# Attention layer: VectorE takes the lower parts of the projected rows before the mask of tile 6, at the turn from one batch to the next

## The edit

In VectorE's unit, at tile step 4 of a unit that takes over a batch, the two `take_h` now stand ahead of `mask(v, 6)`; before, they stood behind it. Nothing else differs, and the programs of the other engines are the same.

```diff
             def unit(v, first=False, last=False, out_unit=False, h_batch=None, prev_out=None, next_out=None, back=()):
                 for t in range(T):
+                    if t == 4 and h_batch is not None:
+                        take_h(h_batch, 0)
+                        take_h(h_batch, 1)
                     if t < 6:
                         mask(v, t + 2)
                     elif not last:
...
                         mask(v + 1, t - 6)
 
-                    if t == 4 and h_batch is not None:
-                        take_h(h_batch, 0)
-                        take_h(h_batch, 1)
                     early = {0: any(t_back == 0 for t_back, b in back), 4: any(t_back == 4 for t_back, b in back)}
```

## The program it belongs to

```python
def gat_layer(x, graph, W, b):
    h = x @ W
    s = jnp.einsum('bnd,bmd->bnm', h, h) * graph
    s = jnp.where(s == 0.0, NEG_INF, s)
    a = jax.nn.softmax(s, axis=2)
    return jnp.einsum('bnm,bmd->bnd', a, h) + b
heads = jax.vmap(lambda W, b: gat_layer(flow_x, graph, W, b))(Wh, bh)
cat = jnp.moveaxis(heads, 0, 2).reshape(B, N, H * D)
x = jax.nn.leaky_relu(cat, negative_slope=0.01)
out = gat_layer(x, graph, W_out, b_out)
return jax.nn.leaky_relu(out, negative_slope=0.01)
```

## Baseline

| what | value |
|---|---|
| median of three runs | 2208.67 us (2205.35 to 2208.78) |
| profiled execution, its own time | 2210.83 us |
| span of that profile | 2208.9 us |
| granted TensorE clock, mean of the span | 0.961 |
| PE busy | 1939.6 us (88%) |
| ACT busy | 1551.6 us (70%) |
| DVE busy | 1516.3 us (69%) |
| POOL busy | 1377.8 us (62%) |
| PE share of the chain that ended last | 71% |
| DVE share of that chain | 9% |

### One profiled run, no edit

One profiled execution on the slowest core, in us unless ns is written; L12 is line 12 of the kernel. 1 busy time (PEld: TensorE's weight loads), 2 busy tenths in 40 slices (PEclk: granted clock), 3 DMA queues, 4 the chain that ended last, 5 costly groups with the idle time before them and its releaser, 6 DMA issues.

```text
span 2208.9 us, 38559 instructions
## 1 busy us (share of the span) xinstructions
PE 1939.6 (88%) x9575; PEld 966.1 (44%) x9582; DVE 1516.3 (69%) x2686; ACT 1551.6 (70%) x2406; POOL 1377.8 (62%) x817
## 2 busy tenths in 40 slices
PE   4977766389999999999999999999999999999994
PEld 3442222144544444454454444445445445444442
DVE  2538997666766775776677677667667766765676
ACT  2204444278887886888788788778878877887883
POOL 0025998247665765766667576666756766675663
PEclk9989998599999999999999999999999999999997
DMA  7100000045444543544444454544544554454543
GB/s 191 38 0 0 0 0 1 10 77 103 87 86 82 100 81 72 107 82 91 84 91 90 76 100 83 100 84 76 104 76 86 95 95 77 82 100 70 92 86 67
DMA packets 635425, 166.91 MB, mean 76 GB/s; under 512 B 631920, under 2 KB 633200, under 8 KB 635376
## 3 DMA queue, kind: packets, MB, share of 16 engines
q1 hardware_dynamic: 628672, 160.90, 39.0%
q10 hardware_dynamic: 6704, 5.40, 0.9%
HBM read 13.13 MB, written 2.10 MB: 7 GB/s over the span
## 4 chain that ended last, share of the span: by engine, by line
PE 71%; DVE 9%; issue 8%; POOL 4%; ACT 2%; SPq 2%; DMA 1%; DVEq 1%; POOLq 0%; ACTq 0%
PE ps L826 17%; PE ps L839 12%; PE ps L855 11%; PE ps L859 11%; PE ps L873 6%; PE ps L866 3%; PE ps L891 3%; PE ps L639 2%; POOL adjT L1552 2%; PE ps L880 2%; POOL tmp_d L1548 2%; DVE onorm L1388 2%; DVE pt L1377 2%; PE ps L881 1%; ACT probs L447 1%
## 5 line engine op out<-in xcount | busy, mean ns | idle before, releaser
L1365 DVE CUSTOM_DVE_ANT_0 masked<-ps,adj_mask,cur_scale 128x1024 f32<-128x1024 f32 x576 | 739.0, 1283 | 462.6 <-PE ps L826 323.4
L1597 POOL TENSOR_TENSOR d_lo<-probs,d_hi 128x1024 f16<-128x1024 f32 x288 | 614.6, 2134 | 228.7 <-ACT d_hi L456 208.5
L1589 POOL TENSOR_SCALAR zm<-zc 128x512 f32<-128x512 f32 x144 | 276.3, 1919 | 356.4 <-issue 292.3
L839 PE MATMUL ps<-ident,probs 128*128 128x128 f32 x2304 | 307.2, 277 | 50.8 <-DVE ax L1401 25.8
L826 PE MATMUL ps<-ax,y_hi 128*128 (+1 forms) x1152 | 346.0, 382 | 1.7 <-ACT ax L545 1.1
L826 PE MATMUL ps<-ax,y_lo 128*128 (+1 forms) x1152 | 345.8, 382 | 0.0
L447 ACT ACTIVATE probs<-masked,neg_max 128x1024 f32<-128x1024 f32 x288 | 330.2, 1147 | 4.6
L447 ACT ACTIVATE probs<-masked,shift 128x1024 f32<-128x1024 f32 x288 | 327.3, 1136 | 0.9 <-DVE shift L1369 0.5
L839 PEld LDWEIGHTS ps<-ident,probs 128*128 128x128 f32 x2304 | 267.7, 143 | 130.1 <-DVE pt L1377 52.9
L456 ACT ACTIVATE d_hi<-probs 128x1024 f16<-128x1024 f32 x288 | 304.2, 1056 | 19.9
L464 ACT ACTIVATE pt<-ps 128x512 f32<-128x512 f32 x288 | 171.7, 596 | 171.2 <-PE ps L839 167.2
(11 more groups left out here) (253 smaller groups left out, 2416.8 us busy)
## 6 DMA issues: line engine op xcount, KB each, us to landing
pt_hi<-d_hi SPq DMA_TRANSPOSE x288, 3.2
pt_lo<-d_lo SPq DMA_TRANSPOSE x288, 3.3
adjT<-in_adjT ACTq DMA_DIRECT2D x8, 512.0 KB, 12.1
tmp_d<-in_adj SPq DMA_DIRECT2D x8, 512.0 KB, 3.3
x_nat<-in_x SPq DMA_DIRECT2D x8, 256.0 KB, 7.5
out<-x SPq DMA_DIRECT2D x4, 512.0 KB, 4.5
w_all<-in_WhT ACTq DMA_DIRECT2D x2, 256.0 KB, 6.3
w_out<-in_W_out ACTq DMA_DIRECT2D x2, 256.0 KB, 7.4
```

The lines of the kernel that those rows point to most:

```text
L839: last = nc.tensor.transpose(ps[:, 4 + m // 4, m % 4 * P:m % 4 * P + P], probs[:, t % 4, m * P:m * P + P], ident[:])
L1365: nc.vector.tensor_tensor_reduce(out=masked[:, t % 2, :], in0=ps[:, 2 * (t % 2):2 * (t % 2) + 2, :].rearrange("p a b -> p (a b)"), in1=adj ...
L1589: g.tensor_scalar(zm[:, cc, :], zc[:, cc, :], 0.0, -0.99, ALU.min, ALU.mult).then_inc(s("zm"), 1)
L1597: g.tensor_tensor(d_lo[:, t, :], probs[:, t, :], d_hi[:, t, :], ALU.subtract).then_inc(s("d_lo"), 1)
```

## Measured

Faster: a run takes 1.2% less time than it did.

| | before | after |
|---|---|---|
| median | 2208.73 us (4 runs, 2205.35 to 2209.16) | 2181.82 us (4 runs, 2179.38 to 2183.31) |
| span of the profiled execution | 2208.9 us | 2177.5 us |
| PE idle before L839, ended by the lower parts | 25.8 us, 8 times | none |
| PE busy | 1939.6 us | 1932.9 us |
| DVE, ACT, POOL busy | 1516.3, 1551.6, 1377.8 us | 1514.3, 1551.0, 1377.8 us |

The ratio of after to before is 0.9875, with a 95% interval of 0.9864 to 0.9887: 27.6 us less by the ratio, 26.9 us by the medians. The time, 2182 us, lies in the predicted range, in its lower part.

What follows compares the result with a forecast made beforehand. Where the change acts, the prediction took TensorE to be held by VectorE. Eight turns at 2.9 us each give 23 us, and 2208.7 - 23 gives 2186 us, range 2180 to 2194 us.

Steps and rivals of the forecast that it cites:

- That VectorE had room: On VectorE ahead of the mask of tile 6: 3.56 us idle, so both lower parts, 1.53 us together, would fit.
- Gain per turn: At the transposes of tile 4: 2.9 us of TensorE's 3.29 us wait gained, as ScalarE's copy moves 2.9 us earlier.
- all engines go on as before: Behind the next transposes, which wait for tile 4's copies: all engines continue unchanged, 2.9 us earlier.
- The feared other side: VectorE ahead of the mask: late upper parts delay mask and exponential, 8 x 1.5 = 12 us, 2221 us; slower: chance 0.02.

## Looking back

### Why the prediction was right, and which term was too small

- Main cause: TensorE no longer waits for VectorE's lower parts: what ScalarE's 16-bit copy of the projected rows, the upper part, leaves over. Before, they stood behind the mask of tile 6 on VectorE, whose input comes later, and TensorE, held ahead of the transposes of tile 4, was idle 25.8 us in 8 turns (the units that take over a batch); after, no wait for them is left. With VectorE's order of before but TensorE fed with matmuls of no use during the wait, the eight turns took 230.84 us; with the changed order 206.92 us, both at full clock. That is 23.9 us for the order alone, where the medians differ by 26.9 us.
- That VectorE had room: predicted, the two parts (1.53 us) would fit in its idle time ahead of the mask. They did; the mask starts 3.10 us after the first upper part, against 3.11 us. The room left over is about 0.70 us in six of the turns. One more 0.79 us operation there made those turns 0.35 us longer.
- VectorE takes its work in program order: the lower parts' inputs were complete 1.7 us before the mask even started, and they waited behind it. The Trainium skill says that VectorE's queue is strictly first in, first out ("PSUM — Partial Sum Buffer", section "Engine vs sequencer instructions"); this trace agrees.
- Gain per turn: predicted 2.9 us, since the copies of tile 4 would then come behind ScalarE's exponential and VectorE's mask; the number was read from ScalarE's copy. Measured: in turn 4 the transposes of tile 4 start 3.46 us earlier (2.76 us behind the first upper part against 6.22), the next ones 2.30 us after them instead of 1.97 us, which leaves 3.13 us; the turns whose clock had not fallen are 3.1 us shorter. The forecast was right in that a part of the wait is not gained. The copy that sets it is VectorE's, behind the mask, which moved by 3.13 us; ScalarE's moved by 2.99 us. With one lower part alone moved, the wait was 2.48 us and a turn at full clock 0.78 us shorter: the gain follows the wait.
- The term left out: the prediction let all engines go on as before behind the next transposes, only earlier. They had not gone on at full speed. In the profiled execution of before, the granted clock was 0.68 to 0.82 as the mean of the 9 us behind the wait in four turns, and these turns were 1.4 to 2.5 us longer than with the matmuls of no use. With these matmuls the eight turns were 7.3 us shorter in sum than in that execution of before and 4.6 us shorter than in a second one, and the time was 4.4 us shorter (1.1 to 7.5). Some 0.6 us of this is no matter of the clock: in most turns the transposes start 0.1 us sooner behind these matmuls than out of the idle wait. What the order does not explain of the change's gain, 26.9 - 23.9 = 3.0 us, is an estimate from medians of times and sums of turns, and it lies in that interval. The direction and the mechanism of the forecast held; 23 us instead of 26.9 was this term and 0.1 to 0.2 us a turn.
- The feared other side, upper parts that come too late for VectorE, did not appear: VectorE waits 1.33 us for them (10.2 us in 8 turns), in time that was idle anyway.
- Open: why the clock falls behind some of these waits and not behind others. The kernel before had four such turns in one execution and three in another, turns 1, 2 and 8 in both and turns 3 to 6 in neither. With one lower part ahead of the mask the wait was shorter, and still five turns had it, two of them turns that had not had it before.

### What to carry to other kernels

When one engine's program order puts work that another engine waits for behind work whose input is not there yet, look at the idle time ahead of the latter. If the awaited work's inputs are ready in it and the work fits, swapping the two can cost nothing and give back most of the other engine's wait; here the mask kept its place and 3.1 us of 3.3 us came back in a turn. What ends last after the swap, here a copy behind the mask, sets how much. A TensorE wait of about 3 us cost up to 2.5 us more than its length here: look at the granted clock of the stretch behind it, and at how unequal repetitions of the same code are in length. When spare time is read off one repetition, read it off several.

### What the runs showed of the hardware

- The clock fell behind an idle stretch of TensorE: with the 3.1 to 3.3 us wait, behind 7 of 16 turns in two executions; with a wait of 2.3 to 2.5 us, behind 5 of 8; with the wait filled by 14 matmuls, behind none of 8; with a wait of 0.5 us or less, behind none of 8; with none, behind none of 16. In the fallen part eight transposes took 1.95 us instead of 1.09 us, 1.8 times as long, where the two clocks, 2.4 and 1.2 GHz, stand 2 to 1.
- Turn 7 took 31.35 us in one execution of the kernel before and 28.84 us in another. The Trainium skill describes a gate with these two levels that follows how busy TensorE has lately been, and says that the slow start of one and the same kernel varied from run to run with the gate's phase ("TensorE: Matmul & The Clock Gate", "Part 1: The HAM clock gate"). The two levels and the variation agree with the runs, here in the middle of a kernel; that the phase is the reason no run here shows.
- TensorE's work of no use made a kernel faster: 0.9980 of the time (0.9966 to 0.9995), though the transposes behind the wait started at most 0.12 us sooner a turn.
